# Expert phase of an adaLN layer on eight cores: down products one tile later, four scaled buffers, feature rounding ahead of weight rounding

## The chip, the cores and the metric

The kernel runs on all 8 cores of one Trainium2 chip. Every core computes one sequence of the batch of eight, with no exchange between cores. The metric is the device time of the slowest core in microseconds (us). Each core has a matrix engine (PE, with its weight load PEld shown apart), a vector engine (DVE), an activation engine (ACT), a general engine (POOL) and a queue engine (SP). They run their own instruction streams and wait for each other through semaphores.

## The reference, cut to what matters

```python
h = _layernorm(x) * (1 + ca) + sa
x = x + ga * gated_delta_attention(h)            # some 80% of the span, not touched by the change
h = _layernorm(x) * (1 + cb) + sb
scores = sigmoid(h @ gate_w.T)                   # 16 experts in 4 groups
# the 2 best groups by their maximum, then the 4 best experts in them, weights normed to 1
h1 = einsum('td,eid->tei', h, W1);  h3 = einsum('td,eid->tei', h, W3)
g = silu(h1) * h3 * combine[:, :, None]          # combine: token x expert, 0 where not chosen
y = einsum('tei,edi->td', g, W2)
z = silu(h @ Ws1.T) * (h @ Ws3.T) @ Ws2.T        # shared expert of width 352
x = x + gb * (y + z)
```

A core has 256 tokens of width 256. There are 16 experts of inner width 176. All experts are computed for all tokens, and the routing weight makes unwanted ones zero.

## The kernel before

The change touches `experts_phase` alone. The expert inner dimension (16 x 176 = 2816) is cut into 22 routed tiles of 128 rows, and the shared one (352) into two tiles of 128 and a tail of 96. `TILE_ORDER` puts the 3 shared tiles first, so steps 0 to 2 are shared and steps 3 to 24 routed (`FIRST` = 3, `STEPS` = 25). Numbers of tiles below are these step numbers.

What happens to one tile s, and the names in the profile:

- **Weights in two parts.** A product of fp32 accuracy is made from three products of rounded operands (fp32r): high x high, low x high and high x low. ACT rounds the tile's up weights (`Fh`, `split_high`), POOL subtracts to get the remainder (`Fl`). There are 4 such buffers (`SPLITS`). The features h are split once, into `hh` (ACT) and `hl` (DVE).
- **up(s)** on PE: 12 products into one of 4 PSUM banks (`UP_BANKS`), half a bank for h1 and half for h3. Its lines are L2131 and L2132 (high and low weights by `hh`) and L2137 (`hl`).
- **gate(s)** on ACT: `silu` of h1 (L2225). **half_gate(s)** on DVE: `half` = silu x h3 (L2312), which frees the PSUM bank. There are 12 `half` buffers.
- **weigh(s)** on PE (L2145): one product spreads the routing weights of the tile's expert over 128 rows in PSUM. **scale(s)** on DVE: `inner` = half x weights (L2329).
- **scaled_high(s)** on ACT: `innerh` (L2231); **scaled_low(s)** on DVE: `innerl` = inner - innerh (L2321). **down_high(s)** on ACT and **down_low(s)** on POOL do the same to the down weights: `W2h` (L2236), `W2l` (L2282). Each has `SCALED` buffers, 3 of them.
- **down(s)** on PE (L2161): 6 products added to `yacc`. For the shared tiles it is 4 products of plain fp32 straight from `half`.

Order of the work is written out by hand for each engine, and an engine never passes a waiting instruction. PE first runs up(0) to up(11), with `score_experts` after up(0), the three shared downs after up(2), up(3) and up(4), and the transposes of the routing weights (`comb_turned`, L2198) after up(7) (`BACK` = 7). In this stretch DVE computes the routing, with four half_gate calls set between its steps. `done` makes each routing step wait for the step ahead of it. In `half_gate` of a shared tile DVE also waits for its own result and raises `inner_done`, since down takes `half` itself. The routing weights come back through `comb_rows`, `comb_middle` and `csplit`, pieces that ACT and DVE cut in turns, and the first weigh needs the last of them.

Then comes the loop over routed tiles. PE in iteration s issues up(s + 9), weigh(s + 2), down(s - 1) (`LAG` = 9). ACT, at gate(s + 9), goes on with split_high, scaled_high(s) and down_high(s + 1). DVE does scale(s + 1), half_gate(s + 9), scaled_low(s). From s = 16 on there are no ups left; this stretch is called the tail below. At the end DVE multiplies `yacc` by the gate (L2399), adds it to x (L2402), and ACT stores.

The start of the phase on DVE, and the wait of PE for `hl`, read:

```python
            dve.wait_ge(hh_done, KH)
            dve.wait_ge(h_done, KH)
            dve.tensor_tensor(hl[:], k.hT[:], hh[:].bitcast(fp32), ALU.subtract).then_inc(hl_done, 1)
```

Of the kernel before, what the change touches and what calls it, by code (L numbers as in the profile page):

```python
# [16 lines left out]
KH = HID // P  # L17
# [1986 lines left out]
def experts_phase(nc, k, ins, out):  # L2004
# [7 lines left out]

    ALU, ACT, AX, fp32, fp32r, bf16 = k.ALU, k.ACT, k.AX, k.fp32, k.fp32r, k.bf16
    per = EXPERTS // GROUPS
    UP_BANKS, HALVES, SPLITS, SCALED, AHEAD, BACK = 4, 12, 4, 3, 11, 7
    with ExitStack() as ctx:
        def sb(nm, shape, dt=fp32):
            return ctx.enter_context(nc.sbuf_tensor(nm, shape, dt))
# [94 lines left out]
        @block.tensor  # L2113
        def _(pe):
            def up(s):
                if TILE_ORDER[s] == FTILES:
                    wait_weights(pe, s)
                else:
                    pe.wait_ge(fl_done, whole[s])
                if s >= UP_BANKS:  # L2120
                    pe.wait_ge(half_done, s - UP_BANKS + 1)
                for w in (0, 1):
                    if TILE_ORDER[s] == FTILES:
                        for h in range(KH):
                            weights = k.Ft[:, (2 * w + h) * TAIL:(2 * w + h + 1) * TAIL]
                            last = pe.matmul(up_bank(s, w), weights, k.hT[:, h, :], start=(h == 0), stop=(h == KH - 1))
                        continue
                    high, low = (f[(whole[s] - 1) % SPLITS] for f in (Fh, Fl))
                    for h in range(KH):
                        cols = slice((2 * w + h) * P, (2 * w + h + 1) * P)  # L2130
                        pe.matmul(up_bank(s, w), high[:, cols], hh[:, h, :], start=(h == 0), stop=False)  # L2131
                        pe.matmul(up_bank(s, w), low[:, cols], hh[:, h, :], start=False, stop=False)  # L2132
                    if (s, w) == (0, 0):
                        pe.wait_ge(hl_done, 1)
                    for h in range(KH):
                        cols = slice((2 * w + h) * P, (2 * w + h + 1) * P)
                        last = pe.matmul(up_bank(s, w), high[:, cols], hl[:, h, :], start=False, stop=(h == KH - 1))  # L2137
                last.then_inc(up_done, 1)

            def weigh(s):  # L2140

                n = routed[s]
                if n > 2:
                    pe.wait_ge(inner_done, s - 1)
                pe.matmul(weight_bank[n % 2], k.esel[0:96, TILE_ORDER[s], :], csplit[:], start=True, stop=True) \  # L2145
                  .then_inc(weight_done, 1)

            def down(s):
                if s < FIRST:
                    pe.wait_ge(inner_done, s + 1)  # L2150
                    pairs = [(halves[s % HALVES], down_weights(s))]
                else:
                    pe.wait_ge(innerl_done, routed[s])
                    pe.wait_ge(w2l_done, routed[s])
                    r = s % SCALED
                    pairs = [(innerh[r], W2h[r][:]), (innerh[r], W2l[r][:]), (innerl[r], W2h[r][:])]
                if s == 0:
                    pe.wait_ge(zeroed, 1)
                for c in range(CHUNKS):
                    for features, weights in pairs:  # L2160
                        last = pe.matmul(yacc[:, c, :], features[0:rows_of(s), c * P:(c + 1) * P], weights,  # L2161
                                         start=False, stop=True, skip_group_check=True)
                last.then_inc(tile_done, 1)

            def keep_busy(times):

                for _ in range(times):
                    pe.matmul(ps[:, 3, :], k.ident16[:], k.N[LEVELS[-1]][:, 0:4, :].rearrange("p q n -> p (q n)"),  # L2168
                              start=True, stop=True)

            keep_busy(9)
            pe.wait_ge(xn_done, 1)
            for f in range(KH):
                for j in range(CHUNKS):
                    last = pe.transpose(xn_turned[f][:, j * P:(j + 1) * P], norm.xn[:, j, f * P:(f + 1) * P],
                                        k.ident[:])
                last.then_inc(turned, 1)

            def score_experts():
                pe.wait_ge(h_done, KH)  # L2180
                for t in range(CHUNKS):
                    for h in range(KH):
                        last = pe.matmul(logits[:, t * EXPERTS:(t + 1) * EXPERTS], k.hT[:, h, t * P:(t + 1) * P],  # L2183
                                         k.gate[:, h, :], start=(h == 0), stop=(h == KH - 1))
                last.then_inc(logits_done, 1)

            keep_busy(3)
            pe.wait_ge(hh_done, KH)
            for s in range(AHEAD):
                up(s)  # L2190
                if s == 0:
                    score_experts()
                if 0 <= s - 2 < FIRST:
                    down(s - 2)
                if s == BACK:
                    pe.wait_ge(comb_done, 1)
                    for t in range(CHUNKS):
                        last = pe.transpose(comb_turned[:, t * P:(t + 1) * P], comb[:, t, :], k.ident[:])  # L2198
                    last.then_inc(comb_back, 1)
            up(AHEAD)  # L2200
            pe.wait_ge(csplit_done, 2)
            weigh(FIRST)
            weigh(FIRST + 1)
            for s in range(FIRST, STEPS):
                if s + LAG < STEPS:
                    up(s + LAG)
                if s + 2 < STEPS:
                    weigh(s + 2)
                if s > FIRST:
                    down(s - 1)  # L2210
            down(STEPS - 1)

        @block.scalar
        def _(act):
# [35 lines left out]
            act.preload_act_table_set(SILU_SET)  # L2250
            for s in range(STEPS):
                gate(s)
                if s in at and at.index(s) + SPLITS < FTILES:
                    split_high(at.index(s) + SPLITS)
                if s == BACK:
                    act.wait_ge(comb_back, 1)
                    act.wait_ge(cleared, 1)
                    act.activation(comb_high, comb_turned, ACT.Copy).then_inc(high_cut, 1)
                if s == BACK + 1:
                    act.wait_ge(rest_cut, 1)  # L2260
                    act.activation(middle[:], rows[:], ACT.Copy).then_inc(middle_cut, 1)
                if s == BACK + 2:
                    act.wait_ge(rest_cut, 2)
                    act.activation(csplit[32:32 + EXPERTS, :], middle[:], ACT.Copy).then_inc(csplit_done, 1)
                    act.activation(csplit[64:64 + EXPERTS, :], rows[:], ACT.Copy).then_inc(csplit_done, 1)
                if s >= FIRST + LAG:
                    scaled_high(s - LAG)
                if s >= FIRST + LAG - 1:
                    down_high(s - LAG + 1)
            for t in range(STEPS - LAG, STEPS):  # L2270
# [26 lines left out]
        def _(dve):  # L2297
# [36 lines left out]
            for f in reversed(range(KH)):  # L2334
                if f == 0:
                    dve.wait_ge(hh_done, 1)
                dve.tensor_scalar(k.hT[:, f, :], xn_turned[f], k.modT[:, 8 + f:9 + f], k.modT[:, 6 + f:7 + f],
                                  ALU.mult, ALU.add).then_inc(h_done, 1)
            dve.wait_ge(hh_done, KH)
            dve.wait_ge(h_done, KH)  # L2340
            dve.tensor_tensor(hl[:], k.hT[:], hh[:].bitcast(fp32), ALU.subtract).then_inc(hl_done, 1)  # L2341
            dve.memset(yacc, 0.0).then_inc(zeroed, 1)
            dve.memset(csplit[:], 0.0).then_inc(cleared, 1)

# [9 lines left out]
            done(dve.tensor_tensor(equal[:], equal[:], k.low4[:].unsqueeze(1).broadcast_to(  # L2354
                [P, CHUNKS, GROUPS, GROUPS]), ALU.mult))
            done(dve.tensor_tensor(above[:], above[:], equal[:], ALU.add))
            done(dve.tensor_reduce(grank[:], above[:], AX.X, ALU.add))
            done(dve.tensor_scalar(grank[:], grank[:], float(TOPG), None, ALU.is_lt))
            done(dve.tensor_tensor(masked[:], score[:], grank[:].unsqueeze(3).broadcast_to([P, CHUNKS, GROUPS, per]),
                                   ALU.mult))  # L2360
            half_gate(0)

            m = masked[:].rearrange("p t g e -> p t (g e)")
            other = m.unsqueeze(2).broadcast_to([P, CHUNKS, EXPERTS, EXPERTS])
            own = m.unsqueeze(3).broadcast_to([P, CHUNKS, EXPERTS, EXPERTS])
            done(dve.tensor_tensor(eabove[:], other, own, ALU.is_gt))  # L2366
            done(dve.tensor_tensor(eequal[:], other, own, ALU.is_equal))  # L2367
            half_gate(1)
            done(dve.tensor_tensor(eequal[:], eequal[:], k.low[:].unsqueeze(1).broadcast_to(
                [P, CHUNKS, EXPERTS, EXPERTS]), ALU.mult))  # L2370
            done(dve.tensor_tensor(eabove[:], eabove[:], eequal[:], ALU.add))
            half_gate(2)
            done(dve.tensor_reduce(erank[:], eabove[:], AX.X, ALU.add))
            s = score[:].rearrange("p t g e -> p t (g e)")
            done(dve.scalar_tensor_tensor(comb[:], erank[:], float(TOPK), s, ALU.is_lt, ALU.mult))
            half_gate(3)
            done(dve.tensor_reduce(total[:], comb[:], AX.X, ALU.add))
            done(dve.reciprocal(total[:], total[:]))
            dve.tensor_tensor(comb[:], comb[:], total[:].unsqueeze(2).broadcast_to([P, CHUNKS, EXPERTS]),
# [167 lines left out]
```

## Time and profile before

| | |
|---|---|
| time of the kernel before | 381.45 us, median of 3 runs (381.07 to 381.47) |
| the profiled execution's own time | 381.1 us |
| its span, slowest core (core 2) | 379.3 us; the eight cores 377.8 to 379.3 us |
| busy share of the span | PE 94%, PEld 83%, DVE 76%, ACT 69%, POOL 56% |
| attention phase | up to about 306.7 us |
| expert phase | from 306.7 us to the end |

Times in the rows are microseconds from the start of the span. A busy PE means that products were in its pipeline; a product's duration there (0.28 us) is longer than the distance to the next one (0.12 us), because they overlap.

### The profile page before, as it was taken

The page shows a single profiled execution, that of the slowest core. Times are in us where ns is not written, and L with a number is a line of the kernel's source. Part 1 is how long each engine was busy: PE and PEld are TensorE (multiplying, and loading weights), DVE is VectorE, ACT ScalarE, POOL GpSimd, SP SyncE. Part 2 cuts the span into 40 slices and gives each one's busy share as a digit, 9 for nine tenths or more (in the row PEclk, how much of TensorE's full clock was granted, in tenths as well). Part 3 has the DMA queues.
Part 4 walks back from the last instruction along what each step waited for, and adds up shares of the span by engine and source line. Part 5 has one row for each costly group of instructions (what it writes and reads, how often), then busy time and mean ns, then how long its engine had stood idle before and what let it go on. Part 6 is the DMA issues. An engine that isn't in the chain of part 4 may idle for free. (4 is left out here: it accounts for less than half of the span.)

```text
span 379.3 us, 9271 instructions; the slowest of 8 cores (377.8 to 379.3 us)
## 1 busy us (share of the span) xinstructions
PE 357.5 (94%) x3424; PEld 314.8 (83%) x3424; DVE 290.1 (76%) x619; ACT 262.5 (69%) x702; POOL 210.7 (56%) x188
## 2 busy tenths in 40 slices
PE   6977899999999999999999999999999889999995
PEld 4555768889899989999999999998778747999894
DVE  3589978989888997897898889787333667667765
ACT  3663776897888779868877887885835144576563
POOL 0248835549636917935862895390120355799753
PEclk9799999999999999999999999999999999999999
DMA  7970320500310340070052018104610059700000
GB/s 192 307 243 3 88 84 0 167 4 4 113 58 2 83 142 3 2 225 2 0 153 75 2 53 230 33 2 136 200 39 18 0 132 286 250 1 2 0 3 28
DMA packets 9548, 31.90 MB, mean 84 GB/s; under 512 B 2016, under 2 KB 2752, under 8 KB 8352
## 3 DMA queue, kind: packets, MB, share of 16 engines
q1 hardware_dynamic: 9216, 30.79, 27.3%
q8 instruction: 28, 0.46, 0.5%
q10 hardware_dynamic: 288, 0.52, 0.4%
q14 instruction: 16, 0.13, 0.1%
HBM read 31.05 MB, written 0.26 MB: 83 GB/s over the span
## 5 line engine op out<-in xcount | busy, mean ns | idle before, releaser
L1374 POOL TENSOR_TENSOR Wl<-W,Wh 128x512 fp32r<-128x512 f32 x48 | 61.6, 1288 | 63.9 <-ACT Wh L971 50.1
L401 PE MATMUL ps<-hh,Wh 128*128 128x256 f32 x192 | 56.9, 318 | 3.2 <-DVE PT L1559 0.9
L1026 ACT ACTIVATE XZ<-ps 128x512 f16<-128x512 f32 x80 | 45.1, 601 | 12.4 <-PE ps L478 12.1
L402 PE MATMUL ps<-hh,Wl 128*128 128x256 f32 x192 | 50.0, 282 | 0.0
L1382 POOL TENSOR_TENSOR U<-Araw,ident 128x512 f16<-128x512 f32 (+1 forms) x32 | 41.3, 1299 | 14.6 <-DVE Araw L1551 13.8
L1509 DVE SCALAR_TENSOR_TENSOR rawv<-ps,W,rawv 128x255 f32<-128x255 f32 (+2 forms) x96 | 41.7, 475 | 4.7 <-ACT rawv L977 4.0
L1578 DVE TENSOR_TENSOR N<-ps,mlev 128x256 f16<-128x256 f32 x96 | 37.8, 417 | 6.9 <-PE ps L465 6.5
L401 PEld LDWEIGHTS ps<-hh,Wh 128*128 128x128 f32 x192 | 36.6, 190 | 6.8 <-issue 5.0
L406 PE MATMUL ps<-hl,Wh 128*128 128x256 f32 x192 | 38.4, 281 | 0.0
L402 PEld LDWEIGHTS ps<-hh,Wl 128*128 128x128 f32 x192 | 36.8, 192 | 0.1
L1396 POOL TENSOR_TENSOR oscale<-omean,half 128x4 f32<-128x4 f32 x16 | 17.1, 1069 | 35.4 <-ACT omean L1066 35.4
L971 ACT ACTIVATE Wh<-W 128x512 fp32r<-128x512 f32 x45 | 28.7, 637 | 9.9 <-PE ps L406 9.9
L451 PE MATMUL ps<-Y,U 128*128 128x128 f32 x256 | 35.2, 280 | 0.3 <-issue 0.2
L1034 ACT ACTIVATE Y<-ps 128x512 f32<-128x512 f32 x48 | 28.7, 598 | 8.5 <-PE ps L496 6.3
L542 PE MATMUL ps<-WO,gated 128*128 128x256 f32 x128 | 33.6, 389 | 0.8 <-DVE gated L1621 0.8
L451 PEld LDWEIGHTS ps<-Y,U 128*128 128x128 f32 x256 | 31.5, 191 | 1.5 <-issue 1.1
L406 PEld LDWEIGHTS ps<-hl,Wh 128*128 128x128 f32 x192 | 29.7, 190 | 0.0
L2131 PE MATMUL ps_ffn<-hh,Fh 128*128 128x256 f32 x96 | 26.0, 292 | 0.6 <-ACT hh L2244 0.6
L478 PE MATMUL ps<-XZ,N 128*128 128x64 f16 x384 | 26.2, 193 | 0.0
L542 PEld LDWEIGHTS ps<-WO,gated 128*128 128x128 f32 x128 | 22.3, 190 | 3.5 <-DVE gated L1621 1.5
L2132 PE MATMUL ps_ffn<-hh,Fl 128*128 128x256 f32 x96 | 25.0, 282 | 0.0
L1530 DVE TENSOR_TENSOR_SCAN E<-ps,diagb 128x512 f32<-128x512 f32 x16 | 19.5, 1221 | 6.6 <-PE ps L432 6.5
(218 smaller groups left out, 1016.3 us busy)
## 6 DMA issues: line engine op xcount, KB each, us to landing
W<-in_wh SPq DMA_DIRECT2D x7, 1552.0 KB, 8.2
F_rest<-in_fw SPq DMA_DIRECT2D x16, 384.0 KB, 11.7
WO<-in_wo SPq DMA_DIRECT2D x8, 512.0 KB, 3.8
W<-in_fw SPq DMA_DIRECT2D x8, 384.0 KB, 6.6
N<-in_ident SPq DMA_DIRECT2D x6, 256.0 KB, 10.1
W<-in_wh SPq DMA_DIRECT2D x1, 1280.0 KB, 9.3
late<-in_wmod_rest SPq DMA_DIRECT2D x1, 1024.0 KB, 8.4
esel<-in_esel SPq DMA_DIRECT2D x1, 528.0 KB, 9.3
```

Source lines behind the costliest of these rows:

```text
L401: pe.matmul(out, Wh[s][:, b, h, :], k.hh[:, h, :], start=(h == 0), stop=False)
L402: pe.matmul(out, Wl[s][:, b, h, :], k.hh[:, h, :], start=False, stop=False)
L406: last = pe.matmul(out, Wh[s][:, b, h, :], k.hl[:, h, :], start=False, stop=(h == KH - 1))
L451: last = pe.matmul(bank(step)[:, q * P:(q + 1) * P], left(q), right(q), start=True, stop=True)
L542: last = pe.matmul(yacc[:, c, :], gated[:, c, q * P:(q + 1) * P], of(WO, n)[:, b, v, :], start=False, stop=True, skip_group_check=True)
L971: act.activation(Wh[s][:], projection_weights(n, step), ACT.Copy).then_inc(high_done[s], 1)
L1026: ins = act.activation(both, bank(step).rearrange("p (w j b) -> p w j b", w=2, b=b), ACT.Copy)
L1034: empties(act.activation(Y[:, 4 * c:4 * c + 4, :].rearrange("p q n -> p (q n)"), bank(step), ACT.Copy), step)
L1374: pool.tensor_tensor(Wl[s][:], projection_weights(n, step), Wh[s][:].bitcast(fp32), ALU.subtract) \
L1382: pool.tensor_tensor(out[:, 4 * c:4 * c + 4, :], Araw[:, c].rearrange("p b v t -> p (b v) t"), k.ident[:].unsqueeze(1).broadcast_to([P, 4, ...
L1509: last = dve.scalar_tensor_tensor(out[:, b, back:T], src[:, b, 0:T - back], tap(n, step, back, b), out[:, b, back:T], ALU.mult, ALU.add)
L1578: empties(dve.tensor_tensor(half(N[b][:], b, g, 0), columns(bank(step)[:, 0:256], b), mask, ALU.mult), step)
```

## The change

Five edits of order and buffering. No product, no element and no DMA is added or taken away, except that one instruction (`hl`, 128x512) becomes two (128x256 each).

1. PE issues down(s - 2) in iteration s in place of down(s - 1), and the last two downs after the loop.
2. `SCALED` goes from 3 to 4: four buffers each of `innerh`, `innerl`, `W2h`, `W2l`.
3. ACT does scaled_high(s) ahead of split_high.
4. half_gate(0) to half_gate(3) stand earlier between the routing steps.
5. `hl` is computed in halves, and each half is waited for on its own in up(0).

```diff
-    UP_BANKS, HALVES, SPLITS, SCALED, AHEAD, BACK = 4, 12, 4, 3, 11, 7
+    UP_BANKS, HALVES, SPLITS, SCALED, AHEAD, BACK = 4, 12, 4, 4, 11, 7
...
-                    if (s, w) == (0, 0):
-                        pe.wait_ge(hl_done, 1)
                     for h in range(KH):
+                        if (s, w) == (0, 0):
+                            pe.wait_ge(hl_done, h + 1)
                         cols = slice((2 * w + h) * P, (2 * w + h + 1) * P)
...
-                if s > FIRST:
-                    down(s - 1)
-            down(STEPS - 1)
+                if s > FIRST + 1:
+                    down(s - 2)
+            for s in (STEPS - 2, STEPS - 1):
+                down(s)
...
             for s in range(STEPS):
                 gate(s)
+                if s >= FIRST + LAG:
+                    scaled_high(s - LAG)
                 if s in at and at.index(s) + SPLITS < FTILES:
                     split_high(at.index(s) + SPLITS)
...
-                if s >= FIRST + LAG:
-                    scaled_high(s - LAG)
                 if s >= FIRST + LAG - 1:
                     down_high(s - LAG + 1)
...
-            dve.wait_ge(hh_done, KH)
-            dve.wait_ge(h_done, KH)
-            dve.tensor_tensor(hl[:], k.hT[:], hh[:].bitcast(fp32), ALU.subtract).then_inc(hl_done, 1)
+            for f in range(KH):
+                dve.wait_ge(hh_done, f + 1)
+                dve.wait_ge(h_done, KH - f)
+                dve.tensor_tensor(hl[:, f, :], k.hT[:, f, :], hh[:, f, :].bitcast(fp32), ALU.subtract) \
+                   .then_inc(hl_done, 1)
```

On PE, in the loop over routed tiles: L2145 is weigh, L2161 a product of a down, L2131 the first product of the next up. Before, after up(17) (weight buffer Fh0), comes down(7), whose buffers have number 7 mod 3 = 1:

```order
L2137 MATMUL ps_ffn<-hl,Fh0 128x256 x2
L2145 MATMUL ps_ffn<-csplit,esel 128x256
L2161 MATMUL ps_ffn<-W2h1,innerh1 128x256
L2161 MATMUL ps_ffn<-W2l1,innerh1 128x256
L2161 MATMUL ps_ffn<-W2h1,innerl1 128x256
L2161 MATMUL ps_ffn<-W2h1,innerh1 128x256
L2161 MATMUL ps_ffn<-W2l1,innerh1 128x256
L2161 MATMUL ps_ffn<-W2h1,innerl1 128x256
L2131 MATMUL ps_ffn<-hh,Fh1 128x256
```

The changed kernel, on PE at the same place, after the same up(17):

```order
L2137 MATMUL ps_ffn<-hl,Fh0 128x256 x2
L2145 MATMUL ps_ffn<-csplit,esel 128x256
L2161 MATMUL ps_ffn<-W2h2,innerh2 128x256
L2161 MATMUL ps_ffn<-W2l2,innerh2 128x256
L2161 MATMUL ps_ffn<-W2h2,innerl2 128x256
L2161 MATMUL ps_ffn<-W2h2,innerh2 128x256
L2161 MATMUL ps_ffn<-W2l2,innerh2 128x256
L2161 MATMUL ps_ffn<-W2h2,innerl2 128x256
L2131 MATMUL ps_ffn<-hh,Fh1 128x256
```

The down there is now that of tile 6 (buffers 6 mod 4 = 2): every down stands one up and one weigh later.

On ACT, in the same loop, before (L2225 silu, L2219 split_high, L2231 scaled_high, L2236 down_high):

```order
L2225 ACTIVATE silu<-ps_ffn 128x256
L2219 ACTIVATE Fh<-F_rest 128x512
L2231 ACTIVATE innerh<-inner 128x256
L2236 ACTIVATE W2h<-W 128x256
L2225 ACTIVATE silu<-ps_ffn 128x256
```

And on ACT in the changed kernel (all line numbers there are one higher):

```order
L2226 ACTIVATE silu<-ps_ffn 128x256
L2232 ACTIVATE innerh<-inner 128x256
L2220 ACTIVATE Fh<-F_rest 128x512
L2237 ACTIVATE W2h<-W 128x256
L2226 ACTIVATE silu<-ps_ffn 128x256
```

The rounding of the scaled features has passed that of the next up weights.

On DVE, in the routing steps between up(0) and the transposes, before (L2312 is a half_gate, the others are routing):

```order
L2359 TENSOR_TENSOR masked<-score,grank 128x32
L2312 TENSOR_TENSOR half<-silu,ps_ffn 128x256
L2366 TENSOR_TENSOR eabove<-masked 128x512
L2367 TENSOR_TENSOR eequal<-masked 128x512
L2312 TENSOR_TENSOR half<-silu,ps_ffn 128x256
L2369 TENSOR_TENSOR eequal<-eequal,low 128x512
L2371 TENSOR_TENSOR eabove<-eabove,eequal 128x512
L2312 TENSOR_TENSOR half<-silu,ps_ffn 96x256
L2373 TENSOR_REDUCE erank<-eabove 128x32
L2375 SCALAR_TENSOR_TENSOR comb<-erank,score 128x32
L2312 TENSOR_TENSOR half<-silu,ps_ffn 128x256
```

And on DVE in the changed kernel (L2313 is half_gate):

```order
L2359 TENSOR_TENSOR above<-above,equal 128x32
L2313 TENSOR_TENSOR half<-silu,ps_ffn 128x256
L2361 TENSOR_REDUCE grank<-above 128x8
L2362 TENSOR_SCALAR grank<-grank 128x8
L2363 TENSOR_TENSOR masked<-score,grank 128x32
L2313 TENSOR_TENSOR half<-silu,ps_ffn 128x256
L2370 TENSOR_TENSOR eabove<-masked 128x512
L2313 TENSOR_TENSOR half<-silu,ps_ffn 96x256
L2372 TENSOR_TENSOR eequal<-masked 128x512
L2373 TENSOR_TENSOR eequal<-eequal,low 128x512
L2375 TENSOR_TENSOR eabove<-eabove,eequal 128x512
L2313 TENSOR_TENSOR half<-silu,ps_ffn 128x256
```

half_gate(0) has gone up three routing steps, half_gate(1) two, half_gate(2) three and half_gate(3) two. The routing steps keep their order.

## Rows read from the trace of the kernel before

**Rows 1.** Busy time by engine (x instructions) in the routed loop's stretch.

```profile
337.39:364.92 27.53, 26.20 (x212) 24.93 (x212) 19.11 (x35) 15.21 (x42) 22.10 (x22) 1.00 0.01 1
```

**Rows 2.** Chain that ended last, pieces: start, us, engine, tile, line.

```profile
345.30 0.62 ACT Fh L2219
...
346.26 1.54 DVE innerl L2321
347.85 0.97 PE ps_ffn L2161 x6
```

**Rows 3.** PE in time: start, us, line, out<-in, forms, count [idle before <-releaser].

```profile
337.35 0.28 PE L2145 MATMUL ps_ffn<-csplit,esel 96*128 96x256 bf16 x1
...
340.33 0.36 PE L2161 MATMUL ps_ffn<-W2h,innerh 128*128 128x256 f32 x1
...
342.60 0.36 PE L2161 MATMUL ps_ffn<-W2h,innerh 128*128 128x256 f32 x1
...
363.33 0.28 PE L2131 MATMUL ps_ffn<-hh,Fh 128*128 128x256 f32 x1
```

**Rows 4.** POOL in time, same columns, in the routed loop.

```profile
344.05 1.52 POOL L2289 TENSOR_TENSOR Fl<-F_rest,Fh 128x512 fp32r<-128x512 f32 x1
...
346.23 1.29 POOL L2289 TENSOR_TENSOR Fl<-F_rest,Fh 128x512 fp32r<-128x512 f32 x1
...
348.35 1.28 POOL L2289 TENSOR_TENSOR Fl<-F_rest,Fh 128x512 fp32r<-128x512 f32 x1
```

**Rows 5.** DVE in time, one scaled_low in the loop, then three in the tail.

```profile
343.99 0.42 DVE L2321 TENSOR_TENSOR innerl<-inner,innerh 128x256 fp32r<-128x256 f32 x1 [0.40 <-ACT innerh L2231]
...
365.71 0.42 DVE L2321 TENSOR_TENSOR innerl<-inner,innerh 128x256 fp32r<-128x256 f32 x1
...
372.84 0.42 DVE L2321 TENSOR_TENSOR innerl<-inner,innerh 128x256 fp32r<-128x256 f32 x1
373.41 0.72 DVE L2321 TENSOR_TENSOR innerl<-inner,innerh 128x256 fp32r<-128x256 f32 x1 [0.15 <-ACT innerh L2231]
```

**Rows 6.** PE in time, the last down.

```profile
374.19 0.39 PE L2161 MATMUL ps_ffn<-W2h,innerh 128*128 128x256 f32 x1
```

**Rows 7.** All engines in time at the phase's start: four of the rows.

```profile
308.78 4.25 POOL L2289 TENSOR_TENSOR Fl<-W,Fh 128x512 fp32r<-128x512 f32 x3 [0.85 <-DVE ln_xn L101]
...
309.45 1.00 DVE L2337 TENSOR_SCALAR hT<-ps_ffn,modT 128x256 f32<-128x256 f32 x2 [0.75 <-PE ps_ffn L2175]
...
310.63 1.25 DVE L2341 TENSOR_TENSOR hl<-hT,hh 128x512 fp32r<-128x512 f32 x1 [0.18 <-ACT hh L2244]
...
311.93 0.50 PE L2137 MATMUL ps_ffn<-hl,Fh 128*128 128x256 f32 x2 [0.55 <-DVE hl L2341]
```

**Rows 8.** POOL and DVE in time, routing stretch.

```profile
316.48 2.97 POOL L2289 TENSOR_TENSOR Fl<-W,Fh 128x512 fp32r<-128x512 f32 x2 [2.20 <-ACT Fh L2219]
...
317.17 1.13 DVE L2366 TENSOR_TENSOR eabove<-masked 128x512 f32<-128x512 f32 x1
318.33 1.66 DVE L2367 TENSOR_TENSOR eequal<-masked 128x512 f32<-128x512 f32 x1
...
324.30 1.17 DVE L2379 TENSOR_TENSOR comb<-comb,total 128x32 f32<-128x32 f32 x1
```

**Rows 9.** PE in time, from up(3) to the transposes after up(7).

```profile
317.13 1.13 PE L2161 MATMUL ps_ffn<-W,half 128*128 128x256 f32 x4
...
319.29 0.40 PE L2137 MATMUL ps_ffn<-hl,Fh 128*128 128x256 f32 x2
320.56 1.13 PE L2161 MATMUL ps_ffn<-W,half 128*128 128x256 f32 x4 [0.86 <-DVEq L2316]
...
328.14 0.38 PE L2198 MATMUL ps_ffn<-ident,comb 128*16 128x128 f32 x2
```

**Rows 10.** ACT's last cut of csplit.

```profile
333.02 0.41 ACT L2265 ACTIVATE csplit<-comb_rows 16x256 bf16<-16x256 f32 x1
```

**Rows 11.** PE's first two weighs.

```profile
334.12 0.39 PE L2145 MATMUL ps_ffn<-csplit,esel 96*128 96x256 bf16 x2
```

More of the change, by code:

```diff
@@ L2356, in _ @@
             done(dve.tensor_tensor(above[:], above[:], equal[:], ALU.add))
+            half_gate(0)
             done(dve.tensor_reduce(grank[:], above[:], AX.X, ALU.add))
@@ L2360, in _ @@
                                    ALU.mult))
-            half_gate(0)
+            half_gate(1)
             m = masked[:].rearrange("p t g e -> p t (g e)")
@@ L2366, in _ @@
             done(dve.tensor_tensor(eabove[:], other, own, ALU.is_gt))
+            half_gate(2)
             done(dve.tensor_tensor(eequal[:], other, own, ALU.is_equal))
-            half_gate(1)
             done(dve.tensor_tensor(eequal[:], eequal[:], k.low[:].unsqueeze(1).broadcast_to(
@@ L2371, in _ @@
             done(dve.tensor_tensor(eabove[:], eabove[:], eequal[:], ALU.add))
-            half_gate(2)
+            half_gate(3)
             done(dve.tensor_reduce(erank[:], eabove[:], AX.X, ALU.add))
@@ L2375, in _ @@
             done(dve.scalar_tensor_tensor(comb[:], erank[:], float(TOPK), s, ALU.is_lt, ALU.mult))
-            half_gate(3)
             done(dve.tensor_reduce(total[:], comb[:], AX.X, ALU.add))
```

## The prediction, as put on record before the changed kernel ran

> **What bounds the kernel now.** I read the stages first, then the chain of waits, then each engine in time around every wait of PE. In the routed loop PE is busy for 26.20 of 27.53 us at the full granted clock, 1.00 [rows 1]. So PE bounds this stage, with gaps. The chain shows what a gap is made of [rows 2]: after an up comes ACT's `Fh` (0.62), then `innerh` (0.31), then DVE's `innerl` (1.54), and down starts at 347.85. PE has only a weigh, a down and an up to do in that time, and these take 342.60 - 340.33 = 2.27 us [rows 3]. Undisturbed, an iteration is 2.27 us; with such a wait it is 2.6 to 3.0.
>
> `innerl` is long for one reason. Of two tiles of the same shape one takes 0.42 (at 343.99) [rows 5], the other 1.54 [rows 2]. The long one was asked for at 346.26, when POOL had begun `Fl` at 346.23, and it ended at 347.79, 0.27 us behind the end of that `Fl` (347.52) [rows 4]. The short one came 0.06 us ahead of an `Fl`, which took 1.52 in place of 1.29 [rows 4]. So these two operations, each with two SBUF inputs, exclude each other, and the one that asked first goes first.
>
> In the tail DVE sets the pace: from `innerl` of tile 15 (365.71) to that of tile 23 (372.84) are 8 tiles of 0.89 us [rows 5]. The last one ends at 374.13, and the last down starts at 374.19 [rows 6].
>
> **Down one tile later, four buffers, features first (edits 1 to 3).** In the changed order PE meets no down in iteration 4. From weigh(6) at 337.35 it goes straight on with up(14), about 337.4. Then follow ten iterations (5 to 14) of up, weigh and down. If none waits, they take 10 x 2.27 = 22.7 us, so up(24) starts at 360.1. Before it started at 363.33 [rows 3]. **That is 3.2 us**: 0.7 us is the one down that now stands behind up(24) (6 products, 0.12 apart), and 2.5 are the waits ahead of four of the eleven downs.
>
> Do the waits go? A down now has one more iteration, 2.27 us, and `innerh` comes 0.62 earlier in ACT's queue. The wait to cover is 0.5 to 0.7 us. Even an `innerl` that loses to an `Fl` (1.1 more) is in time. Behind the moved `innerh` on ACT stands `Fh`, now 0.3 later. It feeds `Fl` on POOL and an up four tiles on, some 7 us away, so this costs nothing; without that distance it would cost its 0.3 each time. The fourth buffer gives back what the later down takes: `innerh` and `W2h` of tile t now wait for down(t - 4), which stands where down(t - 3) stood. POOL is the next to be late. It does `Fl` and `W2l` back to back with a spacing of 348.35 - 346.23 = 2.12 us [rows 4]. That is below 2.27, but by 0.15 only.
>
> The tail begins with up(24). After it PE has 12 downs where it had 11. At 0.72 each, and 8 weighs at 0.12, this is 9.6 us. DVE's path from the end of up(24) (363.33 + 1.6 = 364.9) to the last down's start was 9.3, and the last down adds 0.8. So DVE still ends last and the tail keeps its length. The last five downs stand behind weigh(24), which waits for `inner` of tile 22, about 3.0 us ahead of the old start of the last down; 0.12 + 4 x 0.72 = 3.0. The slack is nothing, and I take 0, with 0 to 0.4 in the range (each down at 0.82 as after a wait).
>
> **half_gate earlier (edit 4).** After up(3), whose last two products are at 319.29, down(1) could start at 319.53. It starts at 320.56 [rows 9], since half_gate(1) stands behind `eabove` and `eequal`. Moved ahead of both it is in time: 1.0 us. For down(0) at 317.13 [rows 9] I take 0.2, as half_gate(0) goes up three steps. Together **1.2 us on PE**. What could take it back is `comb`. The transposes stand at 328.14 [rows 9]; `comb` ended at 324.30 + 1.17 = 325.47 [rows 8]. The slack was 2.7 and shrinks to 1.5. The routing steps with two SBUF inputs meet POOL's `Fl` here too: 1.13 and 1.66 at 128x512, and 1.17 even at 128x32 [rows 8]. In the new order `masked` falls into an `Fl` and `eabove` behind it into the next. By the spacings I get `comb` 0.9 to 1.0 later against its start, which leaves 0.5. Also the last cut of `csplit` ended at 333.43 [rows 10], 0.7 ahead of the first weigh at 334.12 [rows 11]; half_gate(4) to (7) now come later behind `comb` and may use that up. I take 0, range 0 to 0.4.
>
> **h's remainder in halves (edit 5).** `hl` was asked for at 310.63 and took 1.25 [rows 7]. POOL's three `Fl` take 4.25 together, where three undisturbed ones (1.29 each, started 1.24 apart) take 3.8; the third was stretched by the rest. So the second ended at about 311.3, `hl` got through at 311.88, and PE waited for it, 0.55 idle. The first half can be asked for when both `hT` are done, 310.45 [rows 7]. It still waits for the `Fl` that ends at 311.3, and is done at 311.55. Now the third `Fl` has been waiting since 311.3. If it goes first, the second half comes at 311.55 + 1.25 + 0.28 = 313.1, and the second product on `hl`, before at about 312.15, is 0.95 late. If DVE keeps its turn, the half is done at 311.9 and PE gains 0.2. The nearest row is `eequal`, asked for 0.03 after `eabove`, with an `Fl` already waiting: POOL went first, and `eequal` ended at 319.99, 0.54 behind the pair of `Fl` (316.48 + 2.97) [rows 8]. Against it: no semaphore stands between the halves. I take +0.95, bounds -0.2 and +0.95. Everything behind shifts with it.
>
> The Trainium skill (SBUF — State Buffer, "Who interferes with whom") says that a tensor_tensor with both inputs in SBUF contends with a GpSimd instruction that reads SBUF, and that whoever issues first holds the shared port for the whole instruction. By that rule one long `hl` pays once and two short ones may pay twice, which speaks against edit 5 and gives the +0.95; without it the sum would have -0.2. The trace agrees with the holding (0.27 behind the end of `Fl`); a pair without a semaphore between no run here shows yet.
>
> **The sum.** -3.2 (loop) - 1.2 (routing) + 0.95 (`hl`) = -3.45. The profiled execution took 381.1 with a span of 379.3, so I expect a span of 375.9 and an own time of 377.65. Against the median 381.45 this gives **378.0 us**.
>
> **Rivals.**
> - *DVE keeps its turn between the halves*: -3.2 - 1.4 = -4.6, **376.9**. Speaks for it: the second half is ready to issue at once. Against: the `eequal` row.
> - *The loop finds another bound.* POOL spaced at 2.12, plus one lost turn per tile (0.23 by the stretched `Fl` of 1.52) is 2.35, above 2.27. The same if `innerl`, now earlier, always meets `W2l` or `Fl`. Ten iterations at 2.40 (24.0) give 1.9 in the loop and with the 0.25 left early -2.1: **379.3**. Against it: POOL was busy 22.10 of 27.53 [rows 1], and its 2.12 held such stretches already.
> - *The waits of down stay*, since their cause lies elsewhere (POOL's `W2l`, say): only the 0.7 of the moved down is left, -0.7 - 0.25, **380.5**.
> - *Slower*: the routing chain loses its turn to POOL again and again. Each lost turn costs up to 1.24. PE stands in front of the transposes when `comb` is later than about 327.8. To eat 3.45 and 0.8 more it would have to end at 332, four lost turns beyond those I counted: **382.3** or above. Against: POOL gets new `Fl` work only when PE gets on, so it runs dry when the chain stalls.
>
> **How the numbers follow.** Chances: forecast 0.43, DVE keeps its turn 0.22, another bound in the loop 0.18, waits stay 0.08, slower 0.03; the remaining 0.06 are small mishaps between forecast and no change. A change of 0.2% (0.76 us) is about what a measurement of this kernel can tell from none. Faster by more than that: 0.43 + 0.22 + 0.18 + 0.07 + 0.04 = 0.94, of which I give 0.02 away to what I have not seen: 0.92. Same 0.05, slower 0.03. The range takes in the first rival with 0.3 below it, and the second with 0.3 above: 376.6 to 379.6.
>
> **What would show it.** (1) No idle time of PE ahead of L2161 from 337 on until up(24), whose first product is 3.45 us earlier than 363.33, near 359.9, and PE iterations of 2.27. (2) `innerl` still at 1.3 in some tiles, without effect. (3) Tail unchanged at 0.89 a tile. (4) down(1) right behind up(3), and the transposes near 327.9. (5) Two `hl`, the second ending near 313.1, with one `Fl` between them. Wrong is the prediction if PE waits at the transposes or the first weigh for more than 0.5 us, if iterations are longer than 2.35, or if the second `hl` follows at once.

## The result, and the profile after

| | before | changed |
|---|---|---|
| time, median (lowest of the runs), us | 381.42 (381.07) | 380.75 (379.36) |
| profiled execution's own time, us | 381.1 | 379.36 |
| its span, slowest core, us | 379.3 | 377.5 |
| busy share: PE, DVE, ACT, POOL | 94, 76, 69, 56% | 95, 77, 69, 56% |

Both kernels ran 20 times here. The ratio of the times is 0.9977, 95% interval 0.997 to 0.9985: about 0.9 us faster, where 3.45 were forecast and the forecast's range began at 1.85. (In three of the runs before and four of the changed kernel's the cores of a die ran at a lower clock, at up to 425 us; the ratio leaves them out.) The phase starts 0.24 us later in this trace than in that of before (306.95 against 306.71), and every comparison below is corrected for that or is a distance between two rows.

**The loop did what was forecast.** Busy time by engine (us, x instructions, then granted clock, DMA share, GB/s) in the stretch of [rows 1]:

```profile
337.39:364.92 27.53, 27.51 (x231) 26.73 (x229) 21.43 (x40) 18.24 (x50) 23.92 (x24) 1.00 0.01 2
```

PE has 27.51 busy us of 27.53, where it had 26.20. PE in time (start, us, line, out<-in, form, count) shows two weighs 2.28 apart, and the start of up(24):

```profile
340.38 0.28 PE L2145 MATMUL ps_ffn<-csplit,esel 96*128 96x256 bf16 x1
...
342.66 0.28 PE L2145 MATMUL ps_ffn<-csplit,esel 96*128 96x256 bf16 x1
...
361.63 0.28 PE L2131 MATMUL ps_ffn<-hh,Fh 128*128 128x256 f32 x1
```

From the first weigh (335.60, before 334.12 [rows 11]) to up(24) (before 363.33 [rows 3]) are 26.03 us, before 29.21: 3.18 less. `innerl` on DVE is still long in some tiles (ns, min/median/max), and no row of PE waits for it:

```profile
L2322 DVE TENSOR_TENSOR innerl<-inner,innerh x18: 417/420/1348, 345.9 to 371.7; 128x256 fp32r<-128x256 f32 x18
```

**The start did not.** PE's waits from 310 on, all of them (us in total, times, longest), and `hl` on DVE:

```profile
PE ps_ffn L2137 <- DVE hl L2343: 1.3, 2, 1.1
PE ps_ffn L2131 <- ACT hh L2245: 0.6, 1, 0.6
```

```profile
310.79 2.49 DVE L2343 TENSOR_TENSOR hl<-hT,hh 128x256 fp32r<-128x256 f32 x2
```

No wait for `innerl` and none for a shared down is left, but that for `hl` has grown. PE in time over the same place, and on to up(2):

```profile
310.89 0.39 PE L2131 MATMUL ps_ffn<-hh,Fh 128*128 128x256 f32 x1 [0.59 <-ACT hh L2245]
...
311.90 0.38 PE L2137 MATMUL ps_ffn<-hl,Fh 128*128 128x256 f32 x1 [0.26 <-DVE hl L2343]
313.33 0.39 PE L2137 MATMUL ps_ffn<-hl,Fh 128*128 128x256 f32 x1 [1.05 <-DVE hl L2343]
313.56 0.28 PE L2131 MATMUL ps_ffn<-hh,Fh 128*128 128x256 f32 x1
313.67 0.28 PE L2132 MATMUL ps_ffn<-hh,Fl 128*128 128x256 f32 x1
...
315.98 0.41 PE L2131 MATMUL ps_ffn<-hh,Fh 128*128 128x256 f32 x1
316.19 0.41 PE L2132 MATMUL ps_ffn<-hh,Fl 128*128 128x256 f32 x1
...
318.11 1.26 PE L2126 MATMUL ps_ffn<-hT,Ft 128*96 128x256 f32 x5
```

The two halves took 2.49 us, so the second waited for a whole `Fl`, and PE's second product on `hl` stands at 313.33 - 0.24 = 313.09, forecast 313.1. That is the +0.95. But then look at the distances between neighbouring products: 0.11 to 0.12 right behind the wait, 0.21 from 315.98 on. Windows of 3 us over that place, after and before (second fence):

```profile
315.00:318.00 3.00, 3.00 (x15) 3.00 (x16) 1.89 (x8) 2.37 (x4) 0.00 (x0) 0.50 0.94 268
```

```profile
315.00:318.00 3.00, 3.00 (x17) 2.24 (x16) 2.58 (x10) 2.56 (x6) 1.52 (x2) 1.00 1.00 310
```

PE was busy all the time in both, at a granted clock of 0.50 (the 1.2 GHz level) after and 1.00 before. PE had stood still for 0.59, 0.26 and 1.05 us ahead of the fall. From the second product on `hl` to up(2)'s first (L2126) are 4.78 us. Before, up(2) began here:

```profile
315.31 1.89 PE L2126 MATMUL ps_ffn<-hT,Ft 128*96 128x256 f32 x8
```

That was 3.16 us behind the second product on `hl`, which stood at about 312.15. **So there is a term of 1.6 us that the forecast did not have.**

It differs by core. Over 310 to 322 the granted clock is 0.86 on seven cores and 0.72 on one, core 4; here the slowest core 1 and that core 4:

```profile
310.00:322.00 12.00, 10.10 (x57) 8.89 (x56) 9.29 (x20) 5.56 (x10) 6.93 (x6) 0.86 0.95 279
```

```profile
310.00:322.00 12.00, 10.70 (x51) 9.46 (x51) 8.71 (x19) 4.26 (x8) 5.38 (x5) 0.72 0.96 290
```

At 0.5 in the slow part and 1.0 outside, 0.86 is 12 x 0.14 / 0.5 = 3.4 us of slow clock, and 0.72 is 6.7 us. Before, all eight cores have 1.00 there. Core 4 with its long fall still ended with the others (377.5 us, as core 1), because its phase began earlier: its second product on `hl` stands at 311.78, core 1's at 313.33.

**Routing.** DVE and POOL in time: `masked` with the step ahead of it, and the `Fl` pair that they met; then PE's down(0), down(1) and the transposes:

```profile
318.39 1.01 DVE L2362 TENSOR_SCALAR grank<-grank 128x8 f32<-128x8 f32 x1
319.43 1.21 DVE L2363 TENSOR_TENSOR masked<-score,grank 128x32 f32<-128x32 f32 x1
...
327.43 0.19 DVE L2382 TENSOR_TENSOR comb<-comb,total 128x32 f32<-128x32 f32 x1
```

```profile
318.09 2.50 POOL L2290 TENSOR_TENSOR Fl<-W,Fh 128x512 fp32r<-128x512 f32 x2 [3.65 <-ACT Fh L2220]
```

```profile
319.86 1.03 PE L2161 MATMUL ps_ffn<-W,half 128*128 128x256 f32 x4
...
322.16 1.02 PE L2161 MATMUL ps_ffn<-W,half 128*128 128x256 f32 x4
...
329.63 0.38 PE L2198 MATMUL ps_ffn<-ident,comb 128*16 128x128 f32 x2
```

From down(0) to the transposes are 9.77 us, where 317.13 to 328.14 [rows 9] were 11.01: 1.24 less. `comb` ended at 327.62, 2.0 ahead of the transposes, where 0.5 were forecast; its last step met no `Fl` here.

**Tail.** DVE's `innerl` still comes every 0.89 us. From the end of the last up on, silu(24) to `fadd`, it is 10.26 us (363.25 to 373.51), and was 10.26 (the second fence). The chain ends so, after and before:

```profile
363.25 0.40 ACT silu L2226
...
369.67 0.13 PE ps_ffn L2145
369.80 3.69 PE ps_ffn L2161 x30
373.51 0.70 DVE fadd L2402
```

```profile
364.95 0.39 ACT silu L2225
...
375.21 0.70 DVE fadd L2399
```

The last weigh and the five downs behind it end the kernel on PE. The forecast had DVE end last and put the slack between the two at nothing; it was a near tie, and PE came last.

### The profile page after: what moved, and what is told of

The parts are those of the page before. It is cut to its first block and busy times, and to the rows that moved or that the text cites. A ratio compares the mean times of both kernels' runs of the same rounds, so it can differ in the third digit from the quotient of the medians.

```text
span 377.5 us, 9272 instructions; the slowest of 8 cores (377.0 to 377.5 us)
## 1 busy us (share of the span) xinstructions
PE 357.1 (95%) x3424; PEld 315.8 (84%) x3424; DVE 292.4 (77%) x620; ACT 262.1 (69%) x702; POOL 210.6 (56%) x188
## 5 line engine op out<-in xcount | busy, mean ns | idle before, releaser
L2131 PE MATMUL ps_ffn<-hh,Fh 128*128 128x256 f32 x96 | 26.7, 298 | 0.6 <-ACT hh L2245 0.6
```

## The experiments

Each ratio is to the kernel before on the same chip. That was 381.09 for the first four, 383.95 for the next four (another chip, see the last section) and 381.12 for the last four. Differences between runs of different groups are taken from the ratios (0.001 is 0.38 us), not from the times; the changed kernel has 0.9977, and 0.9983 in run 9.

**1. The changed kernel with `hl` whole again (edit 5 undone).**

```diff
-            for f in range(KH):
-                dve.wait_ge(hh_done, f + 1)
-                dve.wait_ge(h_done, KH - f)
-                dve.tensor_tensor(hl[:, f, :], ...)
+            dve.wait_ge(hh_done, KH)
+            dve.wait_ge(h_done, KH)
+            dve.tensor_tensor(hl[:], k.hT[:], hh[:].bitcast(fp32), ALU.subtract).then_inc(hl_done, 1)
```

> The changed kernel with h's remainder in one piece again (edit 5 undone, edits 1 to 4 kept). Theory A (the two halves lose a turn to POOL, PE then waits 1.3 us in two pieces, and PE's granted clock falls behind that wait): undoing it gives back 0.95 us of waiting and 1.6 us of slow clock, so -3.2 (loop) and -1.2 (routing) against the kernel before are seen in full: 377.0 us (376.6 to 377.6), no slow stretch of the clock near 315 us in the trace. Theory B (the loss has nothing to do with hl; the gains of the loop and the routing are lost in most executions to something that the one profiled execution does not show): 380 us or more, as in the changed kernel.

Measured: 376.91 us, ratio 0.9889 (0.9874 to 0.9904). By the ratios that is 3.4 to 3.6 faster than the changed kernel, by one edit undone. The +0.95 of the wait is less than a third of it. All eight cores have 1.00 over 310 to 322.

**2. The kernel before with `hl` in halves (edit 5 alone).** The same lines, the other way round.

> The kernel before with edit 5 alone. Theory A: slower by 0.95 for the late second half and 1.6 for the clock that falls behind it: 384.0 us (383.4 to 384.4), granted clock near 0.5 for some 3 us from 315 us on. Theory A without the clock (the wait alone): 382.4. Theory B: within 0.4 of the kernel before.

Measured: 383.61 us, ratio 1.0058 (1.0045 to 1.007). Edit 5 alone costs 2.2 us, and the clock falls without any of the other edits. Core 1, where it did not fall, and core 7, the slowest:

```profile
310.00:322.00 12.00, 9.67 (x61) 8.21 (x61) 9.65 (x20) 5.83 (x11) 6.65 (x5) 1.00 0.95 287
```

```profile
310.00:322.00 12.00, 10.24 (x45) 8.98 (x46) 8.64 (x19) 5.35 (x9) 6.93 (x5) 0.72 0.97 289
```

Their spans are 379.7 and 381.8. The second product on `hl` stands at 312.58 in core 1 and at 312.88 in core 7, so the long fall cost 1.8 us here. That is less than in the changed kernel (run 12): at full clock PE waits 0.86 at down(1), as before, and core 7 has no such wait.

**3. The changed kernel with PE kept busy in the wait.** Four extra products (128x512, fp16, into a PSUM bank that nobody reads) stand between the two products on `hl`; the waits stay.

```diff
                     for h in range(KH):
+                        if (s, w, h) == (0, 0, 1):
+                            for _ in range(4):
+                                pe.matmul(ps[:, 6, :], k.ident16[:], ..., start=True, stop=True)
```

> The changed kernel (hl in halves) with four more products of 128x512 (fp16, into a PSUM bank that nobody reads at that time, 0.2 us each) on PE between the product on the first half of hl and the wait for the second. They are extra work whose results are not used. Theory A: the second half is as late as before, but PE is not idle, so its clock stays: the 1.6 us come back and the 0.95 stay, 381.4 - 3.2 - 1.2 + 0.95 = 378.0 (377.6 to 378.5). If the clock has nothing to do with the idle time of PE: 380.7 as the changed kernel, or 0.1 more.

Measured: 377.91 us, ratio 0.9917 (0.9903 to 0.993). PE there:

```profile
311.57 0.39 PE L2142 MATMUL ps_ffn<-hl,Fh 128*128 128x256 f32 x1 [0.27 <-DVE hl L2348]
311.80 1.04 PE L2136 MATMUL ps_ffn<-N,ident 128*128 128x512 f16 x4
312.99 0.39 PE L2142 MATMUL ps_ffn<-hl,Fh 128*128 128x256 f32 x1 [0.16 <-DVE hl L2348]
```

The second product on `hl` is as late as in the changed kernel (1.42 behind the first, there 1.43). Only the idle time is gone, and with it the fall of the clock on all eight cores, and 2.3 to 2.5 us by the ratios. **This separates the two costs of edit 5:** the clock 2.3 to 2.5, the wait itself 377.91 - 376.91 = 1.0 (the same chip), forecast 0.95.

**4. The changed kernel with POOL giving way.** The halves stay; POOL waits for both before its third `Fl`.

```diff
                 pool.wait_ge(fh_done, n + 1)
+                if n == 2:
+                    pool.wait_ge(hl_done, KH)
```

> The changed kernel, with POOL made to wait for both halves of hl ahead of its third Fl. Nothing else is changed. If the second half is late because the waiting Fl goes first: it now follows the first half at once and ends near 311.9 us, PE waits 0.3 plus 0.2 us only, the clock stays, and the time is 381.4 - 3.2 - 1.2 - 0.2 = 376.8 (376.4 to 377.4). The third Fl is 0.6 later, and up(3), which uses it, is 3 us away: no cost. If the second half is late for another reason (the two halves can't follow each other, or wait for a semaphore): 380.7 as the changed kernel.

Measured: 376.88 us, ratio 0.989 (0.9877 to 0.9904). DVE:

```profile
310.55 1.37 DVE L2345 TENSOR_TENSOR hl<-hT,hh 128x256 fp32r<-128x256 f32 x2
```

1.37 in place of 2.49: one `Fl` stood between the halves, and it cost 1.12. The halves still come late enough that PE waits 0.26 once, and the clock stays at full on all cores. As for the rival "DVE keeps its turn", 376.9, the time is what it gave; only DVE doesn't keep its turn by itself.

**5. `hl` whole, and POOL waits for it before its second `Fl`.** `n == 1` and `hl_done, 1` in the lines of 4, on the kernel of 1.

> The changed kernel with hl in one piece, and POOL made to wait for it ahead of its second Fl. hl is then asked for at 310.6 with POOL free, takes 0.69 (its time at this shape with POOL free), and PE's wait of 0.55 us at the kernel before goes to nearly nothing: 0.5 less than hl in one piece alone (376.9), 376.4 (376.1 to 376.8). The second Fl starts 1.3 us later and ends near 312.6; up(1) uses it near 312.7, so there is no slack, and it may cost up to 0.5: then 376.9 again. A larger loss would mean that the Fl chain of the start bounds the first ups.

Measured: 379.37 us, ratio 0.9879 (0.9867 to 0.9892): 4.6 us off the kernel before, the lowest ratio of all. `hl` runs alone, and PE does not wait for it:

```profile
310.86 0.69 DVE L2344 TENSOR_TENSOR hl<-hT,hh 128x512 fp32r<-128x512 f32 x1 [0.18 <-ACT hh L2245]
```

By the intervals it can't be told from 1 (0.9889).

**6. The kernel before with edit 4 alone** (the half_gates earlier).

> The kernel before with edit 4 alone (half_gates earlier between the routing steps). If down(1) waited for half_gate(1) only, PE reaches the transposes 1.2 us earlier and this is kept to the end: 380.0 (379.7 to 380.4) where the kernel before is 381.2. Rival: the routing steps' lost turns make comb late and PE waits there instead: no change or slower.

Measured: 383.27 us, ratio 0.9981 (0.9972 to 0.9989): -0.7, not -1.2. DVE shows what is missing:

```profile
316.45 1.00 DVE L2359 TENSOR_SCALAR grank<-grank 128x8 f32<-128x8 f32 x1
317.49 1.22 DVE L2360 TENSOR_TENSOR masked<-score,grank 128x32 f32<-128x32 f32 x1
318.74 0.42 DVE L2312 TENSOR_TENSOR half<-silu,ps_ffn 128x256 f32<-128x256 f32 x1
```

```profile
316.16 2.50 POOL L2289 TENSOR_TENSOR Fl<-W,Fh 128x512 fp32r<-128x512 f32 x2 [2.18 <-ACT Fh L2219]
```

`grank` and `masked`, 0.2 us steps elsewhere, sit through a pair of `Fl`, and half_gate(1) with down(1) comes 0.26 late behind them. In the changed kernel PE came later to down(1) by the slow clock and found it ready, so its trace showed the whole 1.2; part of that was only hidden there. Run 1, at full clock, bears this out. There down(1) is 0.27 late too, and from down(0) to the transposes are 10.14 us, 0.87 less than before:

```profile
317.18 1.03 PE L2161 MATMUL ps_ffn<-W,half 128*128 128x256 f32 x4
...
327.32 0.38 PE L2198 MATMUL ps_ffn<-ident,comb 128*16 128x128 f32 x2
```

**7. Edits 1 to 3 alone, `hl` whole.**

> Edits 1 to 3 alone (down one tile later, four buffers, innerh ahead of Fh), with hl in one piece and the half_gates where they were. If the loop's 3.2 us are independent of the rest: 378.0 (377.6 to 378.5). Rival: part of the loop's gain needs the earlier half_gates: above 378.5, and the whole is more than its parts.

Measured: 380.81 us, ratio 0.9912 (0.9898 to 0.9927): -3.4, and no wait of PE for `innerl`. 6 and 7 together give -4.1, and 1, which has both, -4.2: the parts add up.

**8. As 1 with edit 3 undone** (on ACT scaled_high again behind split_high).

> Edits 1, 2 and 4 with hl in one piece; ACT rounds the up weights ahead of the features as before (edit 3 undone). With down a tile later the wait is covered by 2.27 us where 0.5 to 0.7 were missing, so the 0.6 us that edit 3 gives back are slack: 376.9 as with it (within 0.3). Rival: innerh ahead of Fh is what removes the waits (it lets innerl ask ahead of the Fl): then some of the four waits stay, 377.5 or more.

Measured: 379.75 us, ratio 0.9888 (0.9875 to 0.9901), as 1. No wait of PE for `innerl` here either. Edit 3 is worth nothing measurable once down stands a tile later.

**9. The changed kernel again,** 12 runs, to see how the clock falls from core to core.

> The changed kernel itself, once more, to see in another execution what its median has over the one profiled first (380.75 against 379.36), and to have it beside the two variants below on one chip. Theory: the slow stretch of PE's clock behind the wait for the second half of hl is not of one length from core to core and execution to execution; the slowest of eight cores decides. Then this profile shows, beside cores with some 3 us of it, one core with 5 us or more, with a span 1.5 to 2 us longer than those; 0.2% below the kernel before. Rival: all eight cores have the same stretch again and the median lies above it for something outside this phase.

Measured: 380.68 us, ratio 0.9983 (0.9974 to 0.9992). The cores of its profiled execution:

```profile
core 1: 379.1 us, clock 0.981
...
core 4: 374.5 us, clock 0.995
```

```profile
310.00:322.00 12.00, 10.12 (x46) 8.68 (x45) 8.35 (x17) 5.75 (x10) 7.18 (x6) 0.72 0.98 303
```

```profile
310.00:322.00 12.00, 10.80 (x71) 9.74 (x72) 9.55 (x19) 5.12 (x12) 6.38 (x5) 1.00 0.97 296
```

The second fence is core 1 with 6.7 us of slow clock, the third core 4 with none: 46 products against 71, and 4.6 us of span between them. Not all of that is the clock, as the phase does not start together. These are the second products on `hl` of core 0 (long fall too, span 377.2), core 4 and core 1:

```profile
311.45 0.39 PE L2137 MATMUL ps_ffn<-hl,Fh 128*128 128x256 f32 x1 [1.05 <-DVE hl L2343]
```

```profile
311.47 0.39 PE L2137 MATMUL ps_ffn<-hl,Fh 128*128 128x256 f32 x1 [1.04 <-DVE hl L2343]
```

```profile
313.60 0.58 PE L2137 MATMUL ps_ffn<-hl,Fh 128*128 128x256 f32 x1 [1.04 <-DVE hl L2343]
```

Core 1 was 2.1 us behind before any fall. Cores 0 and 4 reached this point together, with the same idle times of PE, and ended 2.7 us apart: that is what the long fall costs. Five of the eight cores had the long fall, two the short one. In the first trace of the changed kernel only core 4 had the long one, and it was early, so that execution (379.36) lies 1.4 below the median.

**10. As 3 with two extra products in place of four.**

> As the run with four extra products in the wait for the second half of hl, but with two: PE then idles about 0.65 us there in place of 1.05 (none) and 0.16 (four). Beside the kernel before, which idled 0.55 there and kept its clock, I expect the clock to stay and the time of the run with four: 3.2 below the kernel before. If the total idle time counts (0.59, 0.26 and 0.65 in 2 us), the clock falls in some cores and the time is 1.5 to 2.5 below.

Measured: 380.35 us (lowest 377.82), ratio 0.9964 (0.9946 to 0.9982), 1.4 below the kernel before. The main expectation missed; the result is near its second case, in which the clock falls in some cores. PE's idle times there were 0.59, 0.27 and 0.60. Seven cores had full clock and spans of 374.3 to 376.3, and one fell:

```profile
core 6: 374.3 us, clock 0.994
core 7: 378.8 us, clock 0.981
```

One core in eight is enough, since the slowest sets the time. In the three runs of 377.8 to 378.0 no core's mean clock over the whole span was below 0.989, in the others below 381 one or more had 0.981.

**11. As 1 with three scaled buffers** (edit 2 undone, `SCALED` = 3).

> Edits 1, 3 and 4 with hl in one piece, but three scaled buffers as before (edit 2 undone) while down stands one tile later. In the loop ACT's W2h then waits for a down that PE does behind the same up, about 0.8 us per tile, which the slack of the later down covers. In the tail W2h waits for the end of the down before it and holds up innerh behind it on ACT: about 0.3 us a tile for 8 tiles, 2.5 us. So 1.7 below the kernel before, where with four buffers it is 4.2 below. If the buffers don't matter: 4.2 below.

Measured: 378.56 us, ratio 0.9933 (0.9921 to 0.9945), 1.7 slower than 1; 2.5 were expected. In the tail ACT waits for downs, 0.15 to 0.47 us in six of eight tiles:

```profile
364.13 0.42 ACT L2237 ACTIVATE W2h<-F_rest 128x256 fp32r<-128x256 f32 x1 [0.47 <-PE ps_ffn L2161]
```

`innerl` of tiles 15 to 23 goes from 362.02 to 370.49, 1.06 a tile against 0.89. So edits 1 and 2 belong together: half of what the later down gives comes from the fourth buffer.

**12. The changed kernel, one more profile.**

> One more profile of the changed kernel, for the same question as its other repeat: how long the slow stretch is in each of the eight cores. Theory: lengths from 3 us up to about 7 us, and core spans that follow them.

Measured: 380.31 us. Cores 375.7 to 378.5. Cores 1, 3 and 6 have 0.72 over 310 to 322, two of them the longest (378.5 and 378.4), and two cores have 1.00. Core 3 was 1.6 us early in the phase and ended at 376.8, so the spans follow the start and the fall together. Three cores that reached the second product on `hl` within 0.24 us of each other (312.67 to 312.91) give both prices: core 2 with no fall 375.7, core 0 with the short one 377.1, core 6 with the long one 378.4. With the starts evened out, the short fall costs 1.3 us and the long one 2.8. The short one slowed the stretch itself by 1.6; at full clock PE gives some 0.3 of that back as the wait at down(1).

## Why the prediction was right and where it was wrong

- **Loop, -3.2: right, mechanism and size.** 3.18 in the trace, 3.4 in run 7. Iterations are 2.27 to 2.28, POOL kept up, and an `innerl` of 1.3 costs nothing there. Of edits 1 to 3 the third does nothing (run 8), and the fourth buffer is worth 1.7 (run 11).
- **Routing, -1.2: right in the changed kernel (1.24), too large for the edit by itself (0.7, run 6; 0.87 in run 1's trace).** The forecast saw that `masked` would fall into an `Fl`, but followed that only to `comb` and the transposes. half_gate(1) stands behind `masked` too, and down(1) came 0.26 late (run 6) and 0.27 (run 1). Its reckoning of `comb` was close: in run 1 `comb` ended 0.36 ahead of the transposes, forecast 0.5.
- **Tail, 0: right in size, not in path.** The length is the same to the hundredth, but PE ends it, not DVE. That the two tied is luck as much as reckoning.
- **`hl` in halves, +0.95: here the prediction failed.** The turn was lost as forecast: the second half of `hl`, with no semaphore between it and the first, let a waiting `Fl` go first (run 4 takes that `Fl` away, and 1.12 of the 2.49 us go), and the wait was worth 1.0 (runs 3 and 1). The step took this wait for the whole price and bounded it by +0.95. It left out what PE's stillness does to the clock of what follows, and put that at nothing: 1.3 us of span where 3.4 us run at 1.2 GHz, 2.8 where 6.7 do (run 12), and 2.3 to 2.5 in the median (run 3). Runs 3 and 2 show it from both sides. Put in, the sum is -3.2 - 1.2 + 0.95 + (1.3 to 2.8) = -2.15 to -0.65. The profiled span (-1.8) and the ratio (-0.9) lie in it, and run 9's ratio (-0.65) is at its end.
- **Luck.** With the clock kept (run 3) the change is worth 3.2 by the ratio, near the forecast's 3.45. Part of that is two errors that partly cancel: the loop gave 0.2 more, the routing 0.5 less than forecast.
- **Rivals.** DVE does not keep its turn. No other bound was found in the loop. "Everything behind shifts with it" held for the wait, but was said of a stretch whose speed was taken as given.

What the forecast could have used stood in the same traces: the first page of the profile has a row for PE's clock, and before, this stretch had 0.59 and 0.55 us of idle time at full clock. The Trainium skill (TensorE: Matmul & The Clock Gate, "What's actually happening") says that the throttled state is the default and activity releases it. The traces agree in the main: 0.50 granted behind the third gap, 1.00 when the gap is filled (run 3). But core 4 of run 9 and core 1 of run 2 kept 1.00 behind the same gaps. Edit 5's 1.05 us of idle time could have been a rival with a price of its own.

## What to carry to other kernels

Price a longer wait of the matrix engine twice, once as the wait and once as the clock behind it, and look at the granted clock of every core over that place before believing either. On many cores with one metric the unluckiest core decides, so a fall that hits one core in eight costs nearly as much as one that hits all (380.35 in run 10, 380.68 in run 9), unless that core happens to be early. Do not cut an instruction with two SBUF inputs in two while the general engine has such work waiting: make the other engine wait once instead, which here cost nothing in the end (run 4 is as fast as run 1).

## What the runs showed of the hardware that was not expected

- **The clock falls unevenly.** The same program and the same gaps gave 0, 3.4 or 6.7 us at 1.2 GHz, from core to core and from run to run. What picks the core is not settled by these runs. With `hl` whole (0.59 and 0.53 us idle) it never fell in run 1's trace, nor with 0.59, 0.27 and 0.16 in run 3's. With 0.59, 0.27 and 0.60 in run 10's it fell on one core of eight.
- **A step of 0.2 us on 128x8 can take 1.0.** `grank`, with one SBUF input, took 0.17 before and 1.01 in the changed kernel (318.39 to 319.40), beside the first `Fl` of a pair that began at 318.09 and took 1.25 each. The Trainium skill (SBUF — State Buffer, "Who interferes with whom") counts tensor_scalar among the operations that can take the shared pair of ports; the row agrees.
- **One chip grants 0.81 in dense work.** Runs 5 to 8 were on a chip whose kernel before takes 383.95. In the first trace of the kernel before all eight cores had 1.00 over 320 to 346. In run 7 cores 0 to 3 have 0.89 or 0.90 there and cores 4 to 7 have 0.81 to 0.83. The row is core 4:

```profile
320.00:346.00 26.00, 25.73 (x184) 25.11 (x184) 14.57 (x34) 15.88 (x39) 19.68 (x17) 0.81 0.33 113
```

The ratios there agree with the others (run 8's 0.9888 with run 1's 0.9889).
